# A stacked score operand split over the two partition halves, one head in each

**Profiler page.** How to read it: one execution, slowest core, us unless ns; L and a number is a source line. 1 busy time by engine, 2 the same in 40 slices (tenths; PEclk the granted TensorE clock), 3 DMA queues, 4 the chain that set the end, 5 groups by cost and what they waited for, 6 DMA issues and landing times.

```text
span 380.9 us, 7088 instructions
## 1 busy us (share of the span) xinstructions
PE 349.3 (92%) x2504; PEld 169.9 (45%) x2504; DVE 280.1 (74%) x627; ACT 191.1 (50%) x249; POOL 70.6 (19%) x73
## 2 busy tenths in 40 slices
PE   7967995889999999999999999997999979999795
PEld 3534663333343443443443443442225447658483
DVE  4673793989878778788788778889533167978884
ACT  1581343446656657567666666663345652133131
POOL 3200121795000000000000000397500001120300
PEclk9896998699999999999999999997558999999899
DMA  9898939002201202202202202200000000000001
GB/s 301 117 362 220 315 64 200 4 5 48 54 7 47 53 5 46 52 5 48 50 5 51 47 5 52 47 7 0 9 0 5 2 2 0 1 2 0 2 0 55
DMA packets 18172, 21.86 MB, mean 57 GB/s; under 512 B 1670, under 2 KB 16906, under 8 KB 17742
## 3 DMA queue, kind: packets, MB, share of 16 engines
q1 hardware_dynamic: 17736, 19.50, 21.1%
q0 software_dynamic: 416, 2.10, 2.6%
HBM read 11.89 MB, written 6.82 MB: 49 GB/s over the span
## 4 chain that ended last, share of the span: by engine, by line
PE 66%; DVE 17%; DMA 7%; ACT 4%; issue 4%; POOL 1%; SPq 0%; POOLq 0%; DVEq 0%; ACTq 0%
PE ps L1025 16%; PE ps L1001 16%; PE ps L1011 14%; DMA stk<-mrow 3%; DVE mneg L597 3%; PE ps L956 2%; PE ps L1035 2%; PE ps L1013 2%; PE ps L1003 2%; DVE kv L539 2%; DMA qk_gq<-parts 2%; PE ps L1157 2%; PE ps L1098 2%; DMA x_sb<-x 1%; DVE x_sb L717 1%
## 5 line engine op out<-in xcount | busy, mean ns | idle before, releaser
L597 DVE TENSOR_REDUCE mneg<-ps 128x1 f32<-128x512 f32 x256 | 173.7, 685 | 55.6 <-PE ps L1003 31.5
L428 ACT ACTIVATE parts<-ps 128x1024 f32<-128x1024 f32 x128 | 131.0, 1024 | 97.4 <-PE ps L1013 56.8
L1001 PE MATMUL ps<-stk 76*128 76x512 bf16 x256 | 102.7, 401 | 13.8 <-DVE mneg L597 6.6
L1011 PE MATMUL ps<-stk 76*128 76x512 bf16 x256 | 86.4, 405 | 4.1 <-DMA stk<-mrow 4.1
L1025 PE MATMUL ps<-parts,vb 128*32 128x256 f32 x1024 | 87.1, 410 | 1.1 <-ACT oev L419 0.6
L1001 PEld LDWEIGHTS ps<-stk 76*128 76x128 bf16 x256 | 25.5, 100 | 78.5 <-DVE mneg L597 35.4
L1011 PEld LDWEIGHTS ps<-stk 76*128 76x128 bf16 x256 | 25.1, 102 | 31.9 <-issue 7.0
L1025 PEld LDWEIGHTS ps<-parts,vb 128*32 128x32 f32 x1024 | 21.8, 110 | 39.4 <-issue 36.2
L292 POOL COPY vb<-vc 128x128 f32 (+1 forms) x16 | 4.7, 303 | 173.8 <-PE ps L1025 147.8
L1013 PE MATMUL ps<-cb 128*128 128x128 bf16 x128 | 29.8, 233 | 0.0
L1003 PE MATMUL ps<-cb 128*128 128x128 bf16 x128 | 28.9, 225 | 0.0
(11 more groups left out here) (157 smaller groups left out, 387.2 us busy)
## 6 DMA issues: line engine op xcount, KB each, us to landing
kv<-kv POOLq DMA_DIRECT2D x2, 1016.0 KB, 8.9
stk<-qk_gk SPq DMA_DIRECT2D x8, 192.0 KB
stk<-qk_gq SPq DMA_DIRECT2D x8, 192.0 KB
stk<-qk_sk SPq DMA_DIRECT2D x8, 192.0 KB
stk<-qk_sq SPq DMA_DIRECT2D x8, 192.0 KB
wc<-pk_c SPq DMA_DIRECT2D x1, 1024.0 KB, 16.8
qk_gk<-parts SPq DMA_DIRECT2D x2, 384.0 KB, 5.4
qk_gq<-parts SPq DMA_DIRECT2D x2, 384.0 KB, 5.2
```

The lines of the kernel that those rows point to most:

```text
L428: act.activation(a_buf[:, kt % 2, 2 * p:2 * p + 2, :], ps[:, 2 + 2 * p:4 + 2 * p, :], ACT.Exp) \
L597: dve.tensor_reduce(mneg[:, par, r:r + 1], bank(r % 2), AX.X, ALU.max, negate=True) \
L1001: ins = pe.matmul(dst, stk[:, u, 1, h, P * q:P * (q + 1)], stk[:, u, 0, h, :], start=True, stop=u % 2 == 1)
L1011: ins = pe.matmul(dst, stk[:, u, 0, h, P * kt:P * (kt + 1)], stk[:, u, 1, h, :], start=True, stop=u % 2 == 1)
```

**Timings so far.**

| what | value |
|---|---|
| median of 3 runs | 386.14 us (383.32 to 394.44) |
| the profiled execution's own time | 382.83 us |
| its span in the trace | 380.9 us |
| PE busy | 349.3 us (92%) |
| DVE busy | 280.1 us (74%) |
| ACT busy | 191.1 us (50%) |
| POOL busy | 70.6 us (19%) |
| window 140 to 200 us: PE, DVE, ACT busy | 59.67, 49.24, 39.10 us |
| granted TensorE clock in that window | 1.00 |
| chain that ended last | PE 66%, DVE 17%, DMA 7%, ACT 4% |

**Computes.**

```python
def _mha(x, wq, wk, wv, wo, bias):
    q = (x @ wq).reshape(b, s, H, dh)
    k = (x @ wk).reshape(b, s, H, dh)
    v = (x @ wv).reshape(b, s, H, dh)
    scores = jnp.einsum('bqhd,bkhd->bhqk', q, k) / np.sqrt(dh) + bias
    a = jax.nn.softmax(scores, axis=-1)
    o = jnp.einsum('bhqk,bkhd->bqhd', a, v).reshape(b, s, dm)
    return o @ wo
...
grid_bias = -dist
...
sem_bias = jnp.zeros((s, s), jnp.float32)
...
o1 = _mha(nx, grid_wq, grid_wk, grid_wv, grid_wo, gb)
...
o4 = _mha(nx, sem_wq, sem_wk, sem_wv, sem_wo, sb)
```

**Change tried.** The stack has 63 rows for each head (48 of data, 12 of bias, 3 of the head's own maximum) and holds the even heads in partitions 0 to 62 and the odd heads in partitions 64 to 126. `score` and `score_t` read one half each, and their order alternates between the halves; a `score` product walks through the heads of a pair in turn. The diagonal products, which use all 128 rows, are issued after the score products of a half tile. The loads of a step are four DMAs, not three, and the maxima are written by one DMA a head, not by one for all.

```diff
@@ -22,10 +22,12 @@
 SCALE = 1.0 / DH ** 0.5
 TERMS = 6
 DATA = TERMS * DH
-MROW = 64
+HALF = 64
+BROW = DATA + 12
+KROWS = BROW + 3
+PAIRS = G // 2
 OUTS = 16 * 2 * 3
-LOADS = 16 * (2 + 1)
-ROWS = MROW + 3 * G
+LOADS = 16 * 2 * 2
 STEPS = 2 * B * NG
 VW = 32
 WARM = 20
...
@@ -60,7 +62,7 @@
         wc = sb("wc", [P, W_END])
         rw = sb("rw", [P, R_END])
         cb = sb("cb", [P, 2 * P], BF16)
-        stk = sb("stk", [ROWS, 4, 2, G, S], BF16)
+        stk = sb("stk", [P, 4, 2, PAIRS, S], BF16)
         nxb = sb("nx", [P, B, S])
         nxs = sb("nxs", [P, B, S])
         vc = sb("vc", [P, 2, B * NG, QT, G * DH])
@@ -73,7 +75,7 @@
         oev = sb("oev", [P, S])
         mneg = sb("mneg", [P, 2, G * QT])
         mres = sb("mres", [P, 2, G * QT])
-        mprt = sb("mprt", [P, 2, QT, 3, G], BF16)
+        mprt = sb("mprt", [P, 2, QT, G, 3], BF16)
         mrow = sb("mrow", [G * 3, 2, S], BF16)
         orec = sb("orec", [P, QT * G])
         mv = sb("mv", [P, 4, NT, 2])
@@ -182,8 +184,8 @@
             sp.dma_start(rw[:, :], rows).then_inc(sm["rw_in"], 16)
             sp.dma_start(wb[:, 512:1536], pk_b[:, 512:1536]).then_inc(sm["wb_in"], 16)
             stk_r = stk[:, :, :, :, :].rearrange("r a b c d -> r (a b c d)")
-            sp.dma_start(stk_r[DATA:MROW, :], stk_c).then_inc(sm["cst_in"], 16)
-            sp.dma_start(stk_r[MROW:ROWS, :], stk_o).then_inc(sm["cst_in"], 16)
+            for e in range(2):
+                sp.dma_start(stk_r[HALF * e + DATA:HALF * e + KROWS, :], stk_c).then_inc(sm["cst_in"], 16)
             sp.dma_start(cb[:, :], cst_bf).then_inc(sm["cst_in"], 16)
             sp.dma_start(wc[:, 0:W_W1], pk_c[:, 0:W_W1]).then_inc(sm["wo_in"], 16)
             sp.dma_start(wc[:, W_W1:W_END], pk_c[:, W_W1:W_END]).then_inc(sm["wc_in"], 16)
@@ -204,17 +206,19 @@
             def load(u, bg):
 
                 for side in range(2):
-                    src = qk_dram[u % 2][side].rearrange("n h d j q -> n (d j) h q")
-                    sp.dma_start(stk[0:DATA, u, side, :, :], src[bass.ds(bg, 1)].rearrange("o r h q -> (o r) h q")) \
-                        .then_inc(load_done[u], 16)
-                sp.dma_start(stk[MROW:ROWS, u, 1, :, :].rearrange("r h q -> r (h q)"), stk_o[:, G * S:2 * G * S]) \
-                    .then_inc(load_done[u], 16)
+                    src = qk_dram[u % 2][side].rearrange("n (p e) d j q -> n e (d j) p q", e=2)
+                    for e in range(2):
+                        sp.dma_start(stk[HALF * e:HALF * e + DATA, u, side, :, :],
+                                     src[bass.ds(bg, 1), e].rearrange("o r p q -> (o r) p q")).then_inc(load_done[u], 16)
 
             def max_rows(step, u):
 
                 sp.wait_ge(sm["mt_evac"], step + 1)
-                sp.dma_start(stk[MROW:ROWS, u, 1, :, :],
-                             mrow[:, u % 2, :].unsqueeze(1).broadcast_to([3 * G, G, S])).then_inc(m_done[u], 16)
+                for e in range(2):
+                    for p in range(PAIRS):
+                        h = 2 * p + e
+                        sp.dma_start(stk[HALF * e + BROW:HALF * e + KROWS, u, 1, p, :], mrow[3 * h:3 * h + 3, u % 2, :]) \
+                            .then_inc(m_done[u], 16)
 
             for i in range(3):
                 parts_out(i)
@@ -594,7 +598,8 @@
             def row_max(step, r, par):
 
                 dve.wait_ge(sm["s_ready"], 16 * step + r + 1)
-                dve.tensor_reduce(mneg[:, par, r:r + 1], bank(r % 2), AX.X, ALU.max, negate=True) \
+                c = QT * (2 * (r // 8) + r % 2) + r // 2 % QT
+                dve.tensor_reduce(mneg[:, par, c:c + 1], bank(r % 2), AX.X, ALU.max, negate=True) \
                     .then_inc(sm["s_max"], 1)
 
             def split(step, par, k):
@@ -606,15 +611,15 @@
                 else:
                     dve.wait_ge(sm["split_step"], 4 * step + k)
                 if k == 0:
-                    dve.tensor_copy(mprt[:, par, :, 0, :], m).then_inc(sm["split_step"], 1)
+                    dve.tensor_copy(mprt[:, par, :, :, 0], m).then_inc(sm["split_step"], 1)
                 elif k == 1:
-                    dve.tensor_tensor(r, m, mprt[:, par, :, 0, :], ALU.subtract).then_inc(sm["split_step"], 1)
+                    dve.tensor_tensor(r, m, mprt[:, par, :, :, 0], ALU.subtract).then_inc(sm["split_step"], 1)
                 elif k == 2:
-                    dve.tensor_copy(mprt[:, par, :, 1, :], r).then_inc(sm["split_step"], 1)
+                    dve.tensor_copy(mprt[:, par, :, :, 1], r).then_inc(sm["split_step"], 1)
                 elif k == 3:
-                    dve.tensor_tensor(r, r, mprt[:, par, :, 1, :], ALU.subtract).then_inc(sm["split_step"], 1)
+                    dve.tensor_tensor(r, r, mprt[:, par, :, :, 1], ALU.subtract).then_inc(sm["split_step"], 1)
                 else:
-                    dve.tensor_copy(mprt[:, par, :, 2, :], r).then_inc(sm["m_split"], 1)
+                    dve.tensor_copy(mprt[:, par, :, :, 2], r).then_inc(sm["m_split"], 1)
 
             def o_inv(n):
 
@@ -992,26 +997,43 @@
                 ins.then_inc(sm["fold_mm"], 1)
 
 
+            def rows(h, n):
+                return slice(HALF * (h % 2), HALF * (h % 2) + n)
+
             def score(u, r, step):
 
-                h, q = r // QT, r % QT
+                h, q = 2 * (r // 8) + r % 2, r // 2 % QT
                 dst = bank(r % 2)
+                at = rows(h, BROW)
                 if step is not None:
                     pe.wait_ge(sm["s_max"], 16 * step + r - 1)
-                ins = pe.matmul(dst, stk[:, u, 1, h, P * q:P * (q + 1)], stk[:, u, 0, h, :], start=True, stop=u % 2 == 1)
+                ins = pe.matmul(dst, stk[at, u, 1, h // 2, P * q:P * (q + 1)], stk[at, u, 0, h // 2, :],
+                                start=True, stop=u % 2 == 1)
+                if u % 2 == 1:
+                    ins.then_inc(sm["s_ready"], 1)
+
+            def score_diag(u, r):
+
                 if u % 2 == 0:
-                    ins = pe.matmul(dst[:, P * q:P * (q + 1)], ident_b, diag_b, start=False, stop=True)
-                ins.then_inc(sm["s_ready"], 1)
-
-            def score_t(u, kt, h, step):
-
-                if h % 2 == 0:
+                    q = r // 2 % QT
+                    pe.matmul(bank(r % 2)[:, P * q:P * (q + 1)], ident_b, diag_b, start=False, stop=True) \
+                        .then_inc(sm["s_ready"], 1)
+
+            def score_t(u, kt, h, step, first):
+
+                if first:
                     pe.wait_ge(sm["st_free"], 8 * step + 2 * kt + h // 2 + 1)
-                dst = bank(2 + h)
-                ins = pe.matmul(dst, stk[:, u, 0, h, P * kt:P * (kt + 1)], stk[:, u, 1, h, :], start=True, stop=u % 2 == 1)
+                at = rows(h, KROWS)
+                ins = pe.matmul(bank(2 + h), stk[at, u, 0, h // 2, P * kt:P * (kt + 1)], stk[at, u, 1, h // 2, :],
+                                start=True, stop=u % 2 == 1)
+                if u % 2 == 1 and not first:
+                    ins.then_inc(sm["st_ready"], 1)
+
+            def score_t_diag(u, kt, pair):
+
                 if u % 2 == 0:
-                    ins = pe.matmul(dst[:, P * kt:P * (kt + 1)], ident_b, diag_b, start=False, stop=True)
-                if h % 2 == 1:
+                    for h in (2 * pair, 2 * pair + 1):
+                        ins = pe.matmul(bank(2 + h)[:, P * kt:P * (kt + 1)], ident_b, diag_b, start=False, stop=True)
                     ins.then_inc(sm["st_ready"], 1)
 
             def weighted(u, kt, step, half):
@@ -1042,7 +1064,7 @@
                     pe.wait_ge(sm["o_norm"], normed)
                 for q in range(QT):
                     ins = pe.transpose(bank(7)[0:3 * G, P // 2 * q:P // 2 * (q + 1)].bitcast(BF16),
-                                       mprt[:, par, q].rearrange("p c h -> p (c h)"), ident_b)
+                                       mprt[:, par, q].rearrange("p h c -> p (h c)"), ident_b)
                 ins.then_inc(sm["mt_ready"], 1)
 
             pe.wait_ge(sm["cst_in"], 48)
@@ -1052,6 +1074,7 @@
                 pe.wait_ge(load_done[step], LOADS)
                 for r in range(4 * G):
                     score(step, r, step if 16 * step + r >= 2 else None)
+                    score_diag(step, r)
                     token_unit(16 * step + r)
                     if step == 0 and r == 3:
                         wo_transposes()
@@ -1060,10 +1083,12 @@
                     if step == 1 and r == 8:
                         pe.wait_ge(sm["fold_sb"], 1)
                         max_t(0, 0, None)
-            pe.wait_ge(m_done[0], 16)
+            pe.wait_ge(m_done[0], 16 * G)
             pe.wait_ge(sm["tok_act"], 4 * NT)
-            for h in range(G):
-                score_t(0, 0, h, 0)
+            for pair in range(PAIRS):
+                score_t(0, 0, 2 * pair, 0, True)
+                score_t(0, 0, 2 * pair + 1, 0, False)
+                score_t_diag(0, 0, pair)
 
             def out_t(t):
 
@@ -1109,34 +1134,36 @@
```

(68 more changed lines are left out.)

**After the run.** The kernel now needs 3.6% more time.

| | before | after |
|---|---|---|
| median of 4 runs each | 390.29 us (383.32 to 402.44) | 399.77 us (396.52 to 417.00) |
| ratio after to before | | 1.036, 95% interval 1.021 to 1.051 |
| profiled execution, its span | 382.83 us, 380.9 us | 396.52 us, 393.8 us |
| PE, DVE, ACT busy | 349.3, 280.1, 191.1 us | 335.6, 273.9, 190.9 us |

The kernel became slower by 3.6%, although TensorE does less busy time. The ratio compares the means of the executions that ran near their kernel's fastest (383.32 and 386.14 us before; 396.52, 399.27 and 400.27 us after) and leaves out the longer ones at a lower clock, 417 us among them, so it is not the quotient of the two medians.

What follows compares the result with a forecast made beforehand. VectorE was to bound steps without diagonals (gain 0.5 us) and idle behind the new order in steps with them (+1.2 us). Seven pairs, +5 us, less 1 to 2 us at the end: +3 us, 389 us, range 380 to 397.

Steps and rivals of the forecast that it cites:

- products in the two row halves run side by side: Attention loop: score products in different row halves overlap, four of about 0.21 us cost two, saving PE some 0.43 us per half tile.
- VectorE then bounds: Step without diagonals: VectorE's 16 maxima, splits and normalisation set about 12.5 us against 13.5 before; gain 0.5 us after added waiting.
- the second score product stands between the first one's diagonal and its maximum: Step with diagonals: VectorE idles 0.48 us per half tile, 1.88 us against 1.66; +1.2 us a step after partial hiding.
- the maxima's way, 2.52 us as one DMA and now four transfers, adds 0.5 us of waiting: Step without diagonals: the maxima's way through mrow must fit into a shorter stretch, adding 0.5 us of waiting.
- nothing happens to the clock: Whole kernel: the forecast sum contains no term for a change of the granted clock.
- only the loop and the last two steps change: Whole kernel: the sum counts only seven pairs of loop steps, +5 us, and the last two steps, 1 to 2 us gained.
- the last two steps gain 1 to 2 us: Last two steps of the attention loop: they have no maxima and gain 1 to 2 us.
- the diagonals' loss: Step with diagonals: +1.8 us over eight half tiles, of which splits and PE's transposes hide some, leaving +1.2 us.
- the gain elsewhere: Step without diagonals: about 12.5 us against 13.5 before, less 0.5 us of added waiting, a gain of 0.5 us.

**Why the prediction was wrong.**

The forecast was 389 us, 3 us above the kernel before, with a range of 380 to 397 us. Measured were 399.77 us against 390.29, ratio 1.036 (1.021 to 1.051).

The main cause is the way of the row maxima into the stack. It had been one DMA and is now four, issued behind each other by SyncE at 0.64 us each, 2.76 us with the gaps. In the trace TensorE goes on 3.96 us after the first issue, where the single DMA had taken 2.52 us, and TensorE then stands 1.0 to 1.5 us in a step. With the same four DMAs put in the order of use, and TensorE waiting for each head pair only where its rows are read, the changed kernel took 380.68 us, 0.991 of the kernel before (0.986 to 0.997). A pair of steps (one with diagonals, one without) fell from 29.8 to 27.6 us, against 28.1 before the change. With the DMAs left out (no maximum is subtracted then) it fell to 27.5 us. The converse, four DMAs in the kernel before, gave 449.84 us against 383.55, most of it at a lowered clock: in its steps at the full clock the DMAs cost 1.4 us each.

Step by step:

- That products in the two row halves run side by side: right. Products in different halves start together. The Trainium skill, page "TensorE: Matmul & The Clock Gate", section "The mechanism", says that tiles in different row groups overlap; this case's trace agrees, with two 512-column products both starting at 150.09 us.
- That VectorE then bounds: right for the half tiles whose `score` products have no diagonal. TensorE was expected to have 0.43 us less to do in each, and yet one without any diagonal fell only from 1.54 to 1.45 us; two maxima take 1.36 us. The eight of a pair of steps took 13.43 us before and, with the maxima's DMAs left out, 12.15 us: 1.3 us less, where 1.0 had been forecast without the waiting. In the other eight VectorE idled 0.21 us and more ahead of its maxima even with the diagonal moved forward, so there it didn't bound.
- That the second score product stands between the first one's diagonal and its maximum: right in kind, half the size. VectorE idled 0.65 us ahead of the two maxima and a half tile took 1.93 us, where 1.88 had been worked out. But the prediction set this against a half tile of 1.66 us with two of the four diagonals; six of the eight have all four, and the plain ones among them took 1.78 us before. The eight took 14.65 us before and 15.32 with the maxima's DMAs left out: 0.7 us more, where 1.2 had been forecast. Moving the diagonal ahead of the second product took a pair from 27.5 to 25.7 us with these DMAs left out. Moved forward alone, with the four DMAs waited for as a whole, it gave 403.28 us, and TensorE's waits for the maxima were 1.54 and 1.40 us in place of 1.53 and 1.02: what VectorE gained went into the wait.
- That the maxima's way, 2.52 us as one DMA and now four transfers, adds 0.5 us of waiting, in the steps without diagonals alone: this is the step that failed. The four transfers were named, and no time was given to issuing three more, although the single issue had held the queue for 0.82 us in the trace before. Measured: 1.53 us and 1.02 us of waiting in the two kinds of step, 2.3 us a pair against the 0.5 us allowed.
- That nothing happens to the clock: the sum had no term for it. After the stall that ended at 167.25 us the granted clock fell to its lower level (1.2 GHz) for a stretch: 0.76 of full over 165 to 172 us, against 1.00 over the 25 us before. Three pairs took 31.0 us where the others took 29.8, together 3.7 us. With TensorE waiting for each head pair by itself the clock stayed at 1.00 from 100 to 260 us.
- That only the loop and the last two steps change: the start of the loop moved as much. Before the second copy of maxima to `mrow`, of which there is one a step, 8.3 us were lost. Of these, some 4.6 us are the first maxima, whose four DMAs landed at 68.4 us, not at 63.8, beside GpSimd's 2 MB of copies: the second and third issue took 1.9 and 2.1 us there, against 0.64, and the last DMA 7.4 us. Some 3.4 us are a 128x16 split of the maxima on VectorE that met a product of GpSimd. These two timelines of the kernel after show it, VectorE's and GpSimd's:

```profile
80.24 5.15 DVE L622 CAST mprt<-mres 128x16 bf16<-128x16 f32 x1
```

```profile
79.76 5.59 POOL L313 TENSOR_TENSOR prod<-prod 128x2560 f32<-128x2560 f32 x1
```

The split took 5.15 us, 0.17 us elsewhere in the loop, and ended as the product did; before the change it had taken 1.78 us beside a shorter product. The Trainium skill, page "SBUF — State Buffer", section "🎯 Summary: rules for kernel authors", says that where a VectorE instruction runs in a 2-port mode, or has two inputs in SBUF while GpSimd's reads SBUF, the second of the two to issue is blocked until the first is done; the two rows agree, though no row shows which mode the split ran in.

- That the last two steps gain 1 to 2 us: 8.9 us came. The kernel before had run its last interval at 0.56 of the clock, 22.0 us, where the kernel after had 0.98 and took 13.9. The forecast's reason, that these steps have no maxima, isn't where this came from. It was luck, and it hid two thirds of what the loop lost.

The sum can be closed for a pair of steps. The forecast was 28.1 + 0.7 = 28.8 us. Without its 0.5 us of waiting it says 28.3, where the kernel without the maxima's DMAs took 27.5: the rest was 0.8 us too high (0.5 in the diagonals' loss, 0.3 in the gain elsewhere). The wait was 1.8 us too low (2.3 for 0.5), which makes 29.8, and the clock behind it adds 1.2 us in every other pair. Over the twelve steps of the loop that made 13.5 us more than before, where the forecast had 0.7 us a pair, some 4.

Open stays why some executions of the changed kernels run at half the clock from about 33 to 90 us. One with two DMAs for the maxima and the diagonal moved forward took 399.21 us so, although its pairs of 27.4 us are 1.0 us shorter than those of the kernel with two DMAs alone, which took 386.53 us.

**What to carry to other kernels.**

When an operand's layout splits a transfer on a chain that ends in a wait, count issues and not bytes: four DMAs of three rows each cost 2.76 us of the queue's time where one of 48 rows (12 partitions, four head blocks) cost 0.82. If the split has to stay, put the transfers in the order of use, give each its own semaphore and wait for each where it is read; here that alone took the kernel from 1.036 to 0.991 of the kernel before (399.77 and 380.68 us). Before issuing anything that signals another engine behind an instruction with a wait of its own, ask what the other engine does in the meantime: the diagonal's place cost 1.8 us a pair of steps. And where two costs stand one behind the other, test each with the other taken away: mended alone, the diagonal's place gave nothing back.

**What the runs showed of the hardware that was not expected.**

With all score products in one row half TensorE was busy for 275.4 of 280 us, and yet its mean granted clock was 0.53; the same kernel with the products spread over both halves, less busy (115.6 of 120 us), had 1.00 from 140 to 260 us. Before, it had been taken for granted that a TensorE without idle time has its full clock. The runs don't say what makes the difference.

Stalls of 1.3 to 1.9 us, once a step, cost more by the clock than by themselves. In the old kernel with four DMAs, between 160 and 260 us, the steps behind the longer stall ran at a mean granted clock of 0.69 to 0.70 and took 22.3 us, against 14.35 us without it; those behind the shorter one kept 1.00 and took 15.1 us against 13.75. The kernel took 450 us for 384; the wait alone, about 1.5 us in some 14 steps, would be 21 us.

A DMA of three rows, 3 KB, held the issuing queue for 0.64 us, and one of 48 rows, in the kernel before, for 0.82 us. Beside GpSimd's copies of 2 MB two of the small ones held it for 1.9 and 2.1 us.
